# A gated cross-attention and expert layer on one chip: the first loads in one queue in order of use, work before the loop reordered, divisions after the last maximum, four weights scaled by VectorE, sigmoid by tanh

## What was changed

- SyncE's queue now takes `x`, the first third of the context of batch 0, the rest of `early`, the second third, the mask of batch 0, the last third and `w_v`; ScalarE's queue keeps only the first columns of `early`. The context of batch 1 is issued after the placements of the first key chunk, the mask of batch 1 after those of the second. Weight 1 is issued before `pick_down`, weight 2 after it.
- ScalarE stores key chunk 0 before it builds `place_q`, and key chunk 1 before it counts the mask; the count of batch 1 moves behind two value stores, and two value products are issued by TensorE beside the first score chunk instead of before it. Chunks 0, 7, 8 and 9 are followed by two pieces of side work in place of one.
- `sums` has two buffers, and the divisions of the first three halves (`spread_sums`, `divide`) run behind the last score chunk. So does the fold of the value bias, now in a bank of `ring`.
- ScalarE scales five of the nine weights, VectorE the last four, between the last chunk and the last sum.
- The gate is 0.5 * tanh(s / 2) + 0.5 in place of 1 / (1 + exp(-s)); a gelu on one column is put ahead of it, after the loop.

```diff
 LO_BY_POOL = (1, 3, 5)
-SCALE_AFTER = (2, 6, 8, 10, 12, 14, 16, 18, 21)
+SCALE_AFTER = (1, 4, 7, 9, 12)
+BESIDE_TWICE = (0, 7, 8, 9)
...
         def _(sp):
+            sp.dma_start(x_tok[:, :], d["x"]).then_inc(s["x_loaded"], 16)
             sp.dma_start(ctx_in[:, 0, 0:CH], d["ctx"][0, :, 0:CH]).then_inc(ctx0_loaded[0], 16)
+            sp.dma_start(early[:, FIRST_COLS:EARLY_COLS],
+                         d["early"][:, FIRST_COLS:EARLY_COLS]).then_inc(s["early_loaded"], 16)
             sp.dma_start(ctx_in[:, 0, chunk(1)], d["ctx"][0, :, chunk(1)]).then_inc(ctx0_loaded[1], 16)
             sp.dma_start(mask_raw[MROW:P, 0, :], d["mask"][0, :, :]).then_inc(mask_loaded[0], 16)
-            sp.dma_start(ctx_in[:, 1, 0:NK], d["ctx"][1, :, :]).then_inc(ctx1_loaded, 16)
+            sp.dma_start(ctx_in[:, 0, chunk(2)], d["ctx"][0, :, chunk(2)]).then_inc(ctx0_loaded[2], 16)
+            sp.dma_start(w_v, d["w_v"]).then_inc(s["wv_loaded"], 16)
+
+            def load_weights(e):
+                sp.dma_start(w_raw[:, e % STAGED, :, :], d["w"][e, :, :, :]).then_inc(w_loaded[e % STAGED], 16)
...
...
             for c in range(NCH):
                 for r in (0, 2, 1, 3):
                     place_keys(c, r)
-
-            def load_weights(e):
-                sp.dma_start(w_raw[:, e % STAGED, :, :], d["w"][e, :, :, :]).then_inc(w_loaded[e % STAGED], 16)
-
-
-            sp.dma_start(mask_raw[MROW:P, 1, :], d["mask"][1, :, :]).then_inc(mask_loaded[1], 16)
+                if c == 0:
+                    sp.dma_start(ctx_in[:, 1, 0:NK], d["ctx"][1, :, :]).then_inc(ctx1_loaded, 16)
+                if c == 1:
+                    sp.dma_start(mask_raw[MROW:P, 1, :], d["mask"][1, :, :]).then_inc(mask_loaded[1], 16)
+
             sp.dma_start(late[:, :], d["late"]).then_inc(s["late_loaded"], 16)
             load_weights(0)
             for part in range(2):
...
                 for r in (part, part + 2):
                     sp.dma_start(keys[r:MROW:NTERM, 1, :, 0:NK], k_pair[:, 1, part, :]).then_inc(k1_placed, 16)
+            load_weights(1)
             sp.dma_start(pick_down[:, :, :], d["pick_down"]).then_inc(s["picks_loaded"], 16)
-            load_weights(1)
-            load_weights(2)
-            for e in range(3, NE):
+            for e in range(2, NE):
                 if e >= STAGED:
                     sp.wait_ge(s["w_split"], e - STAGED + 1)
...
         @block.scalar
         def _(act):
             nc.scalar.dma_start(early[:, 0:FIRST_COLS], d["early"][:, 0:FIRST_COLS]).then_inc(s["first_loaded"], 16)
-            nc.scalar.dma_start(x_tok[:, :], d["x"]).then_inc(s["x_loaded"], 16)
-            nc.scalar.dma_start(early[:, FIRST_COLS:EARLY_COLS],
-                                d["early"][:, FIRST_COLS:EARLY_COLS]).then_inc(s["early_loaded"], 16)
-            nc.scalar.dma_start(ctx_in[:, 0, chunk(2)], d["ctx"][0, :, chunk(2)]).then_inc(ctx0_loaded[2], 16)
-            nc.scalar.dma_start(w_v, d["w_v"]).then_inc(s["wv_loaded"], 16)
             act.wait_ge(s["zero_set"], 1)
             nc.scalar.activation(warm[:, 0:1], zero[:, :], ACT.Exp).then_inc(s["warmed"], 1)
+            def store_k0_hi(c):
+                act.wait_ge(s["k_made"], c + 1)
+                nc.scalar.activation(k_pair[:, 0, 0, chunk(c)], k0_bank[c][:, 0:width(c)], ACT.Identity,
+                                     bias=k_bias).then_inc(s["k_hi_made"], 1)
+
+            act.wait_ge(s["first_loaded"], 16)
+            store_k0_hi(0)
             act.wait_ge(s["early_loaded"], 16)
             act.wait_ge(s["place_zeroed"], 1)
             nc.scalar.activation(
                 place_q[:, 2 * PAIRS:].rearrange("m (i r q) -> m i r q", r=NTERM, q=PAIRS)[:, :, 0:2, :],
                 ident.rearrange("m (i q) -> m i q", q=PAIRS).unsqueeze(2).to_broadcast([P, P // PAIRS, 2, PAIRS]),
                 ACT.Copy).then_inc(s["place_made"], 1)
-
-            def store_k0_hi(c):
-                act.wait_ge(s["k_made"], c + 1)
-                nc.scalar.activation(k_pair[:, 0, 0, chunk(c)], k0_bank[c][:, 0:width(c)], ACT.Identity,
-                                     bias=k_bias).then_inc(s["k_hi_made"], 1)
-
-            act.wait_ge(s["first_loaded"], 16)
-            store_k0_hi(0)
             act.wait_ge(s["q_scaled"], 1)
             nc.scalar.activation(q_pair[:, 0, :], q_raw[:, :], ACT.Copy).then_inc(s["q_hi_done"], 1)
...
                                      ring[0:MROW, f, 0:UW], ACT.Copy).then_inc(s["queries_stored"], 1)
+            store_k0_hi(1)
             count_masked(0, HP - 1)
-            store_k0_hi(1)
             store_queries(0)
             store_queries(1)
...
             for c in range(NCH):
                 store_k1(c)
+            for c in range(NCH - 1):
+                store_v(1, c)
             count_masked(1, 1)
-            for c in range(NCH):
-                store_v(1, c)
+            store_v(1, NCH - 1)
             nc.scalar.activation(tanh_g[:, :], gates[0:T, :], ACT.Tanh).then_inc(s["gates_tanh"], 1)
...
                     scale_weights(SCALE_AFTER.index(u))
+            act.wait_ge(s["warmed"], 1)
+            nc.scalar.activation(warm[:, 1:2], zero[:, :], ACT.Gelu).then_inc(s["warmed"], 1)
+
             act.wait_ge(s["xn_turned"], 1)
             nc.scalar.activation(xnT[:, :], pv[:, 0:T], ACT.Copy).then_inc(s["xn_copied"], 1)
             act.wait_ge(s["gate_biased"], 1)
-            nc.scalar.activation(route[:, :], score[:, :], ACT.Exp, scale=-1.0).then_inc(s["score_exp"], 1)
+            nc.scalar.activation(route[:, :], score[:, :], ACT.Tanh, scale=0.5).then_inc(s["score_tanh"], 1)
             for e in range(NE):
                 act.wait_ge(s["up_made"], e + 1)
...
+                pe.wait_ge(s["max_read"], B * CHUNKS)
                 for r in range(2):
-                    mm = nc.tensor.matmul(pv[0:1, S:S + D], v_bias[:, r:r + 1], ow_rows[:, r, :],
+                    mm = nc.tensor.matmul(ring[0:1, 0, 0:D], v_bias[:, r:r + 1], ow_rows[:, r, :],
                                           start=(r == 0), stop=(r == 1))
                 mm.then_inc(s["bias_folded"], 1)
...
             pe.wait_ge(s["wv_loaded"], 16)
+            spread_any(0)
             make_v(0, 0)
-            spread_any(0)
-            pe.wait_ge(s["q_scaled"], 1)
-            make_v(0, 1)
             def score_chunk(g):
...
-                if k == 2 * B - 1:
-                    pe.wait_ge(s["attn_stored"], 1)
...
                 pe.wait_ge(s["exps_done"], u + 1)
-                if u == 0:
-                    pe.wait_ge(s["bias_added"], 1)
...
                 pe.wait_ge(s["pv_summed"], k + 1)
-                pe.wait_ge(s["max_copied"], min(k + 3, 2 * B))
-                nc.tensor.matmul(misc[:, UW:UW + S], spread, sums[:, :], start=True,
+                pe.wait_ge(s["max_copied"], 2 * B)
+                if k:
+                    pe.wait_ge(s["attn_stored"], k)
+                nc.tensor.matmul(misc[:, UW:UW + S], spread, sums[:, k % 2, :], start=True,
                                  stop=True).then_inc(s["spread_made"], 1)
             def project(f):
                 pe.wait_ge(s["attn_stored"], f + 2 * B - 1)
+                pe.wait_ge(s["bias_added"], 1)
                 return nc.tensor.matmul(ring[0:T, 1, 0:D], attn[:, f, :], ow_rows[:, f, :],
                                         start=(f == 0), stop=(f == 1))
             def beside(i):
-                if i < 2:
+                if i < 4:
                     if i == 0:
+                        pe.wait_ge(s["q_scaled"], 1)
+                    if i == 2:
                         pe.wait_ge(s["k_lo_made"], 1)
-                    make_v(0, 2, (i,))
-                elif i < 8:
-                    c = i // 2 - 1
-                    if i == 2:
+                    make_v(0, 1 + i // 2, (i % 2,))
+                elif i < 10:
+                    c = i // 2 - 2
+                    if i == 4:
                         pe.wait_ge(ctx1_loaded, 16)
                     if i % 2 == 0 and c < 2:
                         pe.wait_ge(s["k_lo_made"], c + 2)
...
                         pe.wait_ge(s["v_stored"], 1)
                     make_k(1, c, k1_bank[c], (i % 2,))
                 else:
-                    c = i // 2 - 4
+                    c = i // 2 - 5
                     if i % 2 == 0 and c < 2:
                         pe.wait_ge(s["v_stored"], c + 2)
                     elif i % 2 == 0:
                         pe.wait_ge(s["k1_stored"], 1)
                     make_v(1, c, (i % 2,))
+            i = 0
             for g in range(HALF_CHUNKS + 2):
                 score_chunk(g)
-                beside(g)
+                while i < min(g + 1 + sum(at <= g for at in BESIDE_TWICE), 2 * (2 * NCH + 2)):
+                    beside(i)
+                    i += 1
                 if g == HALF_CHUNKS - 1:
                     pe.wait_ge(s["any_done"], 1)
...
             for u in range(2 * B * UNITS):
                 score_tiles(u)
```

(82 more changed lines are left out.)

## What the kernel has to compute

```python
# x (16,56,128), ctx (16,1500,128), mask (16,56,1500), 16 heads of 8, 8 experts, top 2
q, k, v = layernorm(x) @ qw.T + qb, ctx @ kw.T + kb, ctx @ vw.T + vb      # split into heads
s = where(mask == 0, -1e9, q @ k.T * 8 ** -0.5)
x = x + tanh(g0) * (softmax(s) @ v @ ow.T + ob)
n = layernorm(x)
g = sigmoid(n @ gate_w + bias)
w = top2(g) / (sum(top2(g)) + 1e-6)                    # zero for the other six experts
eo = gelu(n @ up_w[e] + up_b[e]) @ down_w[e] + down_b[e]     # hidden width 512, each e
out = 0.1 * shared_expert(n) + sum_e(w[e] * 0.1 * eo[e])
x = x + tanh(g1) * out / (max(abs(out)) + 1e-6)
```

## Where the time went without the edit

| | before |
|---|---|
| median of 3 runs | 103.4 us (102.79 to 104.12) |
| the profiled execution | 102.69 us |
| its span, slowest core (core 2) | 100.1 us |
| spans of the 8 cores | 98.3 to 100.1 us |
| busy share PE / DVE / ACT / POOL | 80% / 63% / 58% / 55% |
| idle of DVE until batch 1's mask lands | 4.28 us |
| first unit of the loop starts | 37.19 us |
| last value product of the loop starts | 74.69 us |
| first gelu starts | 83.37 us |

### Profiler output for the unedited kernel

One profiled execution on the slowest core, in us unless ns is written; L12 is line 12 of the kernel. 1 busy time (PEld: TensorE's weight loads), 2 busy tenths in 40 slices (PEclk: granted clock), 3 DMA queues, 4 the chain that ended last, 5 costly groups with the idle time before them and its releaser, 6 DMA issues.

```text
span 100.1 us, 2625 instructions; the slowest of 8 cores (98.3 to 100.1 us)
## 1 busy us (share of the span) xinstructions
PE 80.5 (80%) x1074; PEld 60.9 (61%) x1074; DVE 62.8 (63%) x149; ACT 57.9 (58%) x103; POOL 54.8 (55%) x44
## 2 busy tenths in 40 slices
PE   5911899898209958999999998978997978999950
PEld 5900688776208744655665765666766857788740
DVE  4062537996056348799899789704205867797961
ACT  0501469269026257575888997799970039998000
POOL 7100064788400003999999999999999600445000
PEclk9995569999955599999999999999999999999998
DMA  2979451746899999600001465346000000000000
GB/s 52 290 183 298 150 156 51 202 109 121 149 363 197 197 213 337 209 26 8 0 10 18 192 211 182 100 154 205 7 0 0 7 0 0 0 7 0 0 0 23
DMA packets 5220, 11.07 MB, mean 111 GB/s; under 512 B 593, under 2 KB 2865, under 8 KB 5210
## 3 DMA queue, kind: packets, MB, share of 16 engines
q1 hardware_dynamic: 4506, 10.30, 38.0%
q10 hardware_dynamic: 704, 0.62, 2.8%
HBM read 7.79 MB, written 0.06 MB: 78 GB/s over the span
## 4 chain that ended last, share of the span: by engine, by line
PE 49%; DMA 14%; DVE 14%; ACT 9%; SPq 6%; issue 5%; ACTq 1%; DVEq 0%
PE pv L549 11%; PE ring L496 10%; PE st L529 8%; DMA early<-in_early 8%; DMA mask_raw<-in_mask 7%; SPq L258 6%; PE ring L662 4%; DVE max_part L763 3%; PE st L419 3%; PE st L645 3%; ACT hid L392 2%; PE misc L662 2%; PE pv L662 2%; ACT keys L335 2%; ACT L392 1%
## 5 line engine op out<-in xcount | busy, mean ns | idle before, releaser
L763 DVE TENSOR_REDUCE max_part<-ring 112x1 f32<-112x512 f32 (+1 forms) x48 | 31.1, 675 | 6.1 <-PE ring L496 5.9
L377 ACT ACTIVATE probs<-st 128x896 f32<-128x896 f32 x24 | 21.6, 916 | 5.1 <-PE st L529 4.9
L496 PE MATMUL ring<-keys,qrs 121*112 121x512 f16 (+1 forms) x48 | 19.4, 412 | 5.9 <-DVE max_part L763 5.3
L966 POOL TENSOR_TENSOR w_pair<-w_raw,w_pair 128x1024 f16<-128x1024 f32 x9 | 19.2, 2132 | 0.7
L549 PE MATMUL pv<-probs,v_ext 128*32 128x112 f32 (+1 forms) x384 | 14.2, 265 | 0.5 <-DVE sums L782 0.5
L529 PE MATMUL st<-qrs,keys 121*128 121x112 f16 x192 | 13.5, 213 | 1.0 <-ACT qrs L366 1.0
L529 PEld LDWEIGHTS st<-qrs,keys 121*128 121x128 f16 x192 | 11.3, 100 | 4.2 <-ACT qrs L366 1.4
L496 PEld LDWEIGHTS ring<-keys,qrs 121*112 121x112 f16 x48 | 6.2, 131 | 10.9 <-DVE max_part L763 6.6
L917 POOL TENSOR_TENSOR qrs<-queries,any_key 121x448 f16<-121x448 f16 x3 | 3.3, 1105 | 14.8 <-DVE any_key L712 14.7
L549 PEld LDWEIGHTS pv<-probs,v_ext 128*32 128x32 f32 (+1 forms) x384 | 8.5, 109 | 4.7 <-issue 3.8
L923 POOL COPY keys<-keys 57x3000 f16<-57x3000 f16 x2 | 5.4, 2682 | 10.6 <-DVE keys L735 10.6
(11 more groups left out here) (133 smaller groups left out, 110.4 us busy)
## 6 DMA issues: line engine op xcount, KB each, us to landing
w_raw<-in_w SPq DMA_DIRECT2D x9, 512.0 KB, 4.0
keys<-k_pair SPq DMA_DIRECT2D x4, 375.0 KB, 10.1
keys<-k_pair SPq DMA_DIRECT2D x8, 128.0 KB, 2.4
mask_raw<-in_mask SPq DMA_DIRECT2D x2, 375.0 KB, 7.1
ctx_in<-in_ctx SPq DMA_DIRECT2D x1, 750.0 KB, 9.3
ctx_in<-in_ctx SPq DMA_DIRECT2D x2, 256.0 KB, 3.6
keys<-k_pair SPq DMA_DIRECT2D x4, 119.0 KB, 3.2
late<-in_late SPq DMA_DIRECT2D x1, 287.0 KB, 6.4
```

The costliest lines, as they stand in the source:

```text
L377: nc.scalar.activation(probs[:, u % NPROB, :, :], st[:, u % 2, :, 0:UW], ACT.Exp).then_inc(s["exps_done"], 1)
L496: nc.tensor.matmul(ring[0:QW, g % 2, 0:width(c)], qrs[0:ROWS, b, p, :, :].rearrange("r h q -> r (h q)"), keys[0:ROWS, b, p, chunk(c)], sta ...
L763: nc.vector.tensor_reduce(max_part[:, b * PAIRS + p, c:c + 1], ring[0:QW, g % 2, 0:width(c)], AX.X, ALU.max).then_inc(s["max_read"], 1)
L966: nc.gpsimd.tensor_tensor(w_pair[:, e, :, 1, :], w, w_pair[:, e, :, 0, :], ALU.subtract).then_inc(s["w_split"], 1)
```

## A guess before measuring

The prediction saw two long waits on loads ahead of the attention loop, plus smaller chain delays. Terms 3.7 + 0.6 + 4.4 + 1 + 1.2 + 1.3 = 12.2 us, less 1.6: 103.4 - 10.6 = 92.8 us, range 90.0 to 96.8.

## On the chip

Faster: a run takes 5.6% less time than it did.

| | before | after |
|---|---|---|
| median | 103.28 us of 4 runs (102.79 to 104.12) | 98.06 us of 4 runs (97.06 to 99.31) |
| ratio after / before, 95% interval | | 0.9436 (0.9321 to 0.9551) |
| span of the slowest core | 100.1 us (core 2) | 95.6 us (core 5) |

The kernel is faster by 5.6%, some 5.2 us by the medians, about half of the 10.6 us that were predicted, and 98.06 us lies above the range. The fixed points of the run show where the gain arose and where part of it was given back. Each number is the median over the eight cores of the profiled execution, in us from the core's first instruction.

The account below looks back on a forecast made before the run.

Parts of the forecast that it names:

- 1.6 for losses: Ahead of the loop: 1.6 us taken back for batch 1's context queued before placements and mask, and a possibly late fifth-weight scaling.
- The first loads: Ahead of the attention loop: one queue with `x` first makes norm and `early` ready near 5.8 us, gaining 3.7 us.
- the mask count: Before the first score: ScalarE stores the second key chunk ahead of the count, taking 0.69 us off the way; 0.6 us.
- The wait for batch 1's mask: Ahead of the loop: mask issued near 13 us, behind eight placements, lands before the eighth maximum; 4.4 us gained.
- 1 us of clock: After the wait for batch 1's mask, where PE came back at a granted clock of 0.50: about 1 us gained.
- The loop: In the attention loop: one scaling leaves the place ahead of the last maximum copy; with the divisions, 1.2 us gained.
- The table load: Behind the gate's exp: the 1.28 us load leaves the chain if tanh and gelu share a table; counted as 1.3 us.

## Afterwards

### Why the prediction was right in direction and wrong in size

The main cause of the outcome: the loads in order of use, with the work behind them reordered, let the attention loop start 6.5 us earlier (29.39 instead of 35.88 us, median of the cores), and 3.1 of the 7.5 us gained by the end of the loop are lost behind it, because VectorE's work there now meets GpSimd's splits of the weights. With the order of the loads alone the kernel before went from 104.02 to 98.99 us (ratio 0.9484), which its time does not tell from the whole change (98.06 us, ratio 0.9436). With GpSimd's last split held back until the norm was done, the changed kernel took 96.31 us, and with all scalings left to ScalarE 96.21 us.

Forecast were 92.8 us, within 90.0 to 96.8, from a sum of 12.2 us less 1.6 for losses. The steps of the sum:

- **The first loads, 3.7 us predicted, and 0.6 us for the mask count.** The mechanism was right, the load term too high: the first score came 3.5 us earlier for both. With only the order of the loads changed it came 2.6 us earlier; the reordered work brought the other 0.9 where 0.6 were forecast. On core 5 the statistics of `x` began at 3.35 us, and `xn` was turned at 6.28 instead of the 5.8 estimated, behind the first key products. Further on, the prediction did not look at batch 0's mask, which now stands behind more data in the queue and must be counted before the first score: VectorE waits for it up to 1.6 us on seven of eight cores (median 1.1), and on none before. Behind the count there is a collision as well: VectorE's step `any_row`, 0.25 us before on every core, took 1.18 us on every core, until GpSimd's copy of the mask ended. On core 5:

```profile
9.29 0.94 DVE L740 TENSOR_SCALAR keys<-mask_raw 64x1500 f16<-64x1500 int32 x1 [0.62 <-DMA mask_raw<-in_mask]
...
11.84 1.18 DVE L712 TENSOR_SCALAR any_row<-early,masked 57x56 f16<-57x56 f32 x1 [0.82 <-ACT keys L335]
...
10.29 2.68 POOL L930 COPY keys<-keys 57x3000 f16<-57x3000 f16 x1 [7.36 <-DVE keys L740]
```

- **The wait for batch 1's mask, 4.4 us and 1 us of clock.** That the wait goes away was right, the size wrong twice. The stretch from the first score to the loop fell from 16.15 to 13.82 us, 2.3 us for these two terms. First, the 4.45 us that TensorE stood were those of core 2, the slowest, whose page was read; it stood 3.1 to 3.3 us on four other cores and 2.62 us on three. VectorE's wait for the mask itself was 4.28 us on core 2 and 2.43 us in the median. The view of the waits of other cores (us in total, times, longest; cores 0, 3 and 5 of the kernel before):

```profile
DVE keys L800 <- DMA mask_raw<-in_mask: 2.6, 1, 2.6
DVE keys L800 <- DMA mask_raw<-in_mask: 2.5, 1, 2.5
DVE keys L800 <- DMA mask_raw<-in_mask: 1.0, 1, 1.0
```

  On core 5 TensorE's 2.62 us were only in part the load's: VectorE's conversion of the mask took 1.86 us instead of 0.94, beside a subtraction of GpSimd:

```profile
26.59 1.86 DVE L800 TENSOR_SCALAR keys<-mask_raw 64x1500 f16<-64x1500 int32 x1 [0.99 <-DMA mask_raw<-in_mask]
...
29.19 0.41 PE L496 MATMUL ring<-keys,qrs 121*112 121x476 f16 x1 [2.62 <-DVE max_part L763]
```

  Second, the wait became another one. The 750 KB of batch 1's context and then its mask stand in the same queue as the placements of batch 0's keys, and TensorE waits for these up to 2.3 us in the changed kernel (median 0.8), and 1.0 to 4.1 us in the kernel before with only the loads moved. With the context issued ahead of the placements the stretch from the first score to the loop fell further, from 13.82 to 12.86 us. The 1.6 us that the prediction held back for all such losses were of the right kind and too small: all terms ahead of the loop made 9.7 us, 8.1 with the 1.6 taken off, and 6.5 came.
- **The loop, 1.2 us.** Right: 0.96 us (37.06 instead of 38.02 on nearly every core). With the four scalings back on ScalarE the loop took 37.7 us at the shortest, so that most of the gain hangs on them.
- **The table load, 1.3 us.** Wrong: none of it arrived. Tanh did run without a load of its own, with gelu's table in place. But with gelu's way free TensorE's 72 up products stand ahead of the first down product, 3.86 us at the full clock, so that no more than 1.0 us could come (5.9 us from `xn` to the first down product with the load, 4.9 without). And on six of eight cores this way took 6.2 to 6.5 us: on core 5 the products took 5.08 us, part of them at a granted clock of 0.50, after TensorE had stood 2.64 us for `xn`.
- **What no term of the sum had: VectorE and GpSimd at once.** This is the step that failed outright: the sum put the four scalings moved to VectorE at nothing. They run while GpSimd splits weights without a pause, and the last two stand ahead of the last of the sums over heads, for which the projection waits. The second of them starts at 65.91 and ends at 68.53, 2.62 us where the three others took 0.69 to 1.38, while GpSimd's subtraction ran until 67.98 (core 5):

```profile
65.31 3.23 DVE L814 TENSOR_SCALAR w_raw<-w_raw 128x1024 f32<-128x1024 f32 x2
...
65.37 2.61 POOL L976 TENSOR_TENSOR w_pair<-w_raw,w_pair 128x1024 f16<-128x1024 f32 x1
```

  This costs 0.94 us. GpSimd loses too, 0.34 to 0.48 us on each of four instructions, 1.7 us in all; with 0.6 us by which its splits begin later, its last split ends 44.4 us after the start of the loop instead of 42.1. Without the scalings on VectorE it ends at 42.7. So it falls into the middle of the second norm, which takes 4.78 us instead of 2.81; with the split held back the norm took 2.74 us on all eight cores. Before, the split ended 1.6 us after the sum `x_tok` with which the norm begins, and delayed the norm's first step with two inputs in SBUF by 0.1 us at most. The norm's stall costs 2.0 us, and the lower clock on six cores makes the way behind it 0.4 us longer than before, in the median, although the table load is gone. The sum counted VectorE's idle time as free; it asked neither which of its instructions exclude GpSimd's, nor where GpSimd's stream would end.

By the medians of the cores the missing 6.2 us (10.6 less 4.4) are 1.6 ahead of the loop, 0.2 in it, 0.9 at the last sum, 2.0 in the norm and 1.7 at the gate (1.3 forecast, 0.4 lost), 6.4 with rounding. What was not run is the changed kernel with both remedies at once, and a split of the 2.8 us that the reordered work brings ahead of the loop into its parts. That the low clock on the up products follows from the long wait for `xn` is likely but not shown: it is there on six cores after a wait of 2.64 us, but with the gate by exp two cores had the same wait and kept the full clock.

### What to carry to other kernels

Read a wait on all cores before it goes into a sum as a term: the slowest core's page shows its worst case, here 4.45 us of TensorE against a median of 3.1. When a load is brought forward in a queue, look at what now stands behind it, and when it is needed. Before work moves onto VectorE, or a chain of small VectorE steps moves in time, lay GpSimd's instructions over it: an instruction of 0.16 us can last as long as GpSimd's 2.1 us. The end of a long GpSimd stream is worth placing by a wait, but look at what it meets then: held back behind the norm, the split lengthened a step of the gate from 0.17 to 1.78 us.

### What the runs showed of the hardware

- A VectorE instruction on 112x1 values, with two inputs in SBUF, took 1.98 us instead of 0.16 while GpSimd ran a subtraction of 128x1024 values. Instructions of the same size with one input in SBUF beside it (0.15 us each, during GpSimd's cast) were not held up, but one on 57x56 values with one input was (1.18 instead of 0.25 us, beside GpSimd's copy), and so was one on 112x8 values (up to 1.78 instead of 0.17 us, beside GpSimd's subtraction).
- The delay goes both ways: GpSimd's subtraction of a weight took 2.61 us instead of 2.13, and its cast 1.50 instead of 1.04, beside VectorE's scalings.
- Tanh after gelu, and gelu after tanh, loaded no table; a load took 1.28 us.
- A wait of TensorE of 2.64 us for the second `xn` was followed by a granted clock of 0.50 on six cores of the changed kernel, and on two cores of the kernel with the gate by exp it was not. A wait of 0.60 to 0.70 us at the same place, in the kernel before, never was.
